# A Mamba layer followed by a mixture of experts: halved scans, separate h1 and h2 steps, and the last two experts weighed on ScalarE and added on GpSimd

## The edit

- A unit's scan of 1024 elements becomes two of 512, `scan0` (first state of the pair) and `scan1`, each with its own semaphore. `decay` is split in the same way. `decay0` now goes to a single PSUM bank, `decay_bank`, which is filled for one unit at a time; `decay1` keeps a ring of 8 buffers in SBUF. `turn` waits for the half that it reads.
- `h12` is split into `h1` and `h2`, which share a ring of 3 PSUM banks in place of two rings of 2; the fourth bank is `decay_bank`.
- For the last two experts ScalarE writes `eo_bank` times the weight to a new buffer `far` (`weigh`), and GpSimd adds `far` to `o` (`gather`). VectorE's `ev` keeps the shared expert and the first six.
- `du` is written over softplus's buffer `soft`; the ring `hb` has 8 buffers in place of 4, `s` 4 in place of 3.
- All orders are new. In ScalarE's order the table is switched 20 times per turn, before 16 times. There is a new part `a`, one turn later than `b`; h1, h2 and w3 of a tile now stand in the parts `c` and `b` in TensorE's order, before in `d` and `c`.

```diff
@@ -51,50 +51,58 @@
-HB_RING = 4
+HB_RING = 8
...
-S_RING = 3
+S_RING = 4
+H_RING = 3
...
-TABLE_OF = {"soft": "natural_log_exp_and_others", "decay": "natural_log_exp_and_others",
+TABLE_OF = {"soft": "natural_log_exp_and_others", "decay0": "natural_log_exp_and_others",
+            "decay1": "natural_log_exp_and_others",
...
-EV_STEPS = 1 + E * TT
+FAR = 2
+EV_STEPS = 1 + (E - FAR) * TT
...
-c:load_cur.0 c:bbc.4.5.6.7 d:b_out.0 d:bbc.0.1.2.3 m:load_x.0 b:store.0
+e:load_x.0 b:load_cur.0 c:bbc.3.4.5.6.7 d:b_out.0 d:bbc.0.1.2 a:store.0
...
-c:w3.1 c:h12.6 c:w3.2 d:wi_res.0 c:w3.3 d:turn.8 c:h12.7 d:turn.9 c:h12.8 c:w3.4 d:turn.10 c:w3.5 c:h12.9
-d:turn.11 c:w3.6.7 d:wi_res.1 d:turn.12 c:h12.10 d:turn.13.14 c:w3.8.9.10 e:xT.0 c:w3.11 c:h12.11.12 e:wi.0
-d:turn.15 c:w3.12 c:h12.13 d:turn.16.17 e:wi.1 d:turn.18 c:w3.13.14 c:h12.14.15 d:turn.19 c:w3.15 e:bt.0
-d:turn.20.21 c:h12.16.17 d:turn.22 e:dz.0 c:h12.18 d:turn.23 c:w3.16.17.18.19 d:turn.24 e:dz.1 c:h12.19.20
-d:turn.25 c:w3.20.21 d:turn.26.27.28.29.30.31 c:w3.22 d:yT.0 c:w3.23 d:yT.1 c:h12.21 c:w3.24.25.26.27 c:h12.22
-d:wo.0 c:h12.23 e:turn.0 e:ct.0 c:w3.28 e:turn.1 c:w3.29.30.31 e:turn.2 d:x1T.0 c:w3.32.33.34.35 d:h12.0
-e:turn.3 d:h12.1 e:turn.4 d:h12.2 e:turn.5 d:h12.3 e:turn.6 d:h12.4 e:turn.7 d:gate.0 d:w3.0 d:h12.5
+d:wi_res.0 b:h1.9 b:w3.8 d:turn.6 b:w3.9.10 b:h1.10 b:h2.10 d:wi_res.1 b:h1.11 b:w3.11 e:xT.0 b:h2.11 d:turn.7.8
+b:h2.12 b:h1.12.13 b:w3.12.13 d:turn.9 b:h2.13 d:turn.10 b:w3.14.15 e:wi.0 d:turn.11 b:h1.14 d:turn.12 b:h1.15
+b:h2.14 d:turn.13 b:w3.16 b:h2.15.16 b:h1.16.17 b:w3.17 d:turn.14 e:wi.1 b:w3.18 b:h1.18 b:h2.17.18 d:turn.15
+b:w3.19 b:h1.19 d:turn.16 b:h2.19 d:turn.17 e:bt.0 b:h1.20 b:w3.20 b:h2.20 b:w3.21 d:turn.18 b:w3.22.23
+d:turn.19 b:h1.21 e:dz.0 b:h1.22 b:w3.24.25.26.27 e:dz.1 b:h2.21 d:turn.20 b:h2.22 d:turn.21 b:h2.23 c:x1T.0
+b:h1.23 d:turn.22 b:w3.28 d:turn.23 b:w3.29 d:turn.24 b:w3.30 d:turn.25 b:w3.31 d:turn.26 c:h1.0 c:h2.0
+d:turn.27 c:h1.1 b:w3.32 d:turn.28.29 c:h2.1.2 d:turn.30 c:h1.2 d:turn.31 b:w3.33 c:h1.3 b:w3.34 d:yT.0 b:w3.35
+e:turn.0 c:h1.4 d:yT.1 c:h2.3.4 e:ct.0 e:turn.1 c:h2.5 c:gate.0 c:h1.5 e:turn.2 c:h1.6 e:turn.3 c:w3.0.1.2.3
+c:h1.7 d:wo.0 c:h2.6 c:w3.4.5.6.7 c:h1.8 c:h2.7.8.9 e:turn.4.5
...
-c:silu.7.8 d:decay.8.9.10.11 c:silu.9.10 d:wi_res.1 e:xT.0 c:silu.11.12.13 e:wi.0 d:decay.12.13 c:silu.14 e:wi.1
-c:silu.15 e:bt.0 c:silu.16 d:decay.14 c:silu.17.18 d:decay.15 e:zb.0.1 e:soft.0 c:silu.19.20 e:decay.0.1.2.3.4
-c:silu.21 e:decay.5 c:silu.22.23 m:xn.0 e:first.0.1 d:x1n.0 d:x1T.0 d:xh.0 d:silu.0.1.2.3 e:ud.0.1 d:silu.4
-e:decay.6.7 d:silu.5.6 d:gate_exp.0 e:wi_res.0
+d:decay0.11 e:wi.1 b:silu.18 d:decay0.12 b:silu.19 e:bt.0 b:silu.20 d:decay0.13.14 d:decay1.14.15 d:decay0.15
+e:zb.0 b:silu.21.22 e:zb.1 e:soft.0 c:x1T.0 b:silu.23 c:xh.0 b:weigh.0 c:silu.0.1 e:decay0.0 e:decay1.0.1.2
+e:decay0.1 c:silu.2 m:xn.0 c:silu.3.4 e:decay0.2 b:weigh.1 e:first.0.1 e:decay0.3 c:silu.5.6 e:decay0.4
+e:decay1.3 c:gate_exp.0 e:decay1.4.5.6 e:decay0.5 c:silu.7.8 e:decay1.7 e:decay0.6 e:decay1.8 e:wi_res.0
+c:silu.9.10 e:wi_res.1 c:silu.11 e:decay0.7 m:xT.0 e:ud.0.1 c:silu.12.13 e:decay0.8 e:decay1.9.10.11 e:decay0.9
+c:silu.14.15 m:wi.0 d:x1n.0 c:silu.16.17 e:decay0.10 e:decay1.12.13
...
-c:ev.0 c:ginv.0 d:sum.8 c:gated.7 d:sum.9 d:scan.6 d:sum.10 d:scan.7 c:gated.8 c:ev.1 d:sum.11.12 c:gated.9
-d:sum.13 c:gated.10 d:scan.8.9 c:ev.2 c:gated.11 d:sum.14 c:gated.12 d:sum.15 c:gated.13 d:sum.16.17 d:scan.10
-d:sum.18 d:scan.11 c:gated.14 d:sum.19 c:gated.15 d:sum.20.21 c:ev.3 c:gated.16 d:scan.12.13 d:sum.22.23
-c:gated.17.18 c:ev.4 d:scan.14.15 d:sum.24.25.26.27.28.29.30.31 c:gated.19 d:z.0 c:ev.5 d:z.1 e:scan.0
-c:gated.20.21 c:ev.6 e:scan.1 d:x1.0 c:gated.22 e:c.0 c:gated.23 e:scan.2 c:ev.7 f:ln.0 d:xl.0 e:scan.3 e:sum.2
-d:gated.0 e:sum.3 c:ev.8 d:gated.1 e:sum.4 d:gated.2 e:sum.5 d:gated.3 e:sum.6 e:scan.4 d:gated.4 d:gate.0
-e:scan.5 d:gated.5.6 e:sum.7
+d:scan1.4.5.6 b:gated.10.11 b:ev.2 d:sum.7.8 d:scan0.7 b:gated.12 d:sum.9 b:gated.13 d:sum.10 d:scan0.8 d:sum.11
+b:ev.3 d:sum.12 d:scan0.9 b:gated.14.15 d:scan1.7.8 b:gated.16 d:scan1.9 d:scan0.10 d:sum.13 b:gated.17 d:sum.14
+d:scan0.11 d:sum.15 b:gated.18 d:sum.16 b:ev.4 d:sum.17 d:scan0.12 d:scan1.10 b:gated.19.20 d:scan0.13 d:sum.18
+b:ev.5 d:scan0.14 d:scan1.11.12 d:sum.19 b:ev.6 d:scan1.13.14 b:gated.21 d:sum.20.21 d:scan1.15 d:sum.22.23
+b:gated.22 d:sum.24 c:xl.0 d:sum.25 b:gated.23 d:sum.26 d:scan0.15 d:sum.27 c:gated.0 d:sum.28.29 e:scan0.0
+c:gated.1 d:sum.30.31 e:scan0.1 c:gated.2 d:z.0 e:scan1.0 d:z.1 e:scan1.1 e:c.0 c:gated.3.4 e:scan0.2 c:gate.0
+e:scan0.3 c:gated.5 e:sum.2.3 c:ev.0 e:scan0.4 d:x1.0 c:gated.6 e:scan1.2 f:ln.0 e:scan1.3 c:ginv.0 e:scan0.5
+c:gated.7 c:ev.1 e:sum.4.5 c:gated.8 e:scan0.6 e:sum.6 c:gated.9
...
-c:dbu.15 d:delta.0 d:du.0 d:dbu.0.1 c:ymul.0 d:dbu.2 c:rstd1.0 d:dbu.3.4 m:rstd.0 d:dbu.5.6 c:gem.0 d:dbu.7
-c:w.0 d:dbu.8.9.10.11.12.13.14
+d:dbu.8.9.10 c:rstd1.0 d:dbu.11.12.13.14.15 m:rstd.0 e:delta.0 e:du.0 e:dbu.0.1.2 b:gather.0 e:dbu.3 d:ymul.0
+b:gather.1 e:dbu.4.5 c:gem.0 e:dbu.6 c:w.0 e:dbu.7
...
@@ -119,7 +127,7 @@
-    SHIFT = {"f": 1, "m": 0, "e": -1, "d": -2, "c": -3, "b": -4}
+    SHIFT = {"f": 1, "m": 0, "e": -1, "d": -2, "c": -3, "b": -4, "a": -5}
     USED = {part for engine in steps for part, _, _ in steps[engine]}
...
@@ -182,11 +190,11 @@
-        du = sb("du", [P, NH, TOK])
+        du = soft
...
-        decay = sb("decay", [P, DA_RING, GN, TOK])
+        decay = sb("decay", [P, DA_RING, TOK])
...
@@ -218,17 +226,18 @@
+        far = sb("far", [P, TT, P])
...
-        h1_bank = [bank(f"h1_{i}") for i in range(2)]
-        h2_bank = [bank(f"h2_{i}") for i in range(2)]
+        h_bank = [bank(f"h_{i}") for i in range(H_RING)]
+        decay_bank = bank("decay_bank")
...
-        consts, blank = sem("consts"), sem("blank")
+        consts, blank, bank_blank = sem("consts"), sem("blank"), sem("bank_blank")
...
@@ -373,7 +385,7 @@
                     elif step == "store":
-                        sp_eng.wait_ge(ev_done, count(turn, EV_STEPS, EV_STEPS))
+                        sp_eng.wait_ge(gathered, count(turn, FAR, FAR))
                         carry_waits(sp_eng)
...
@@ -452,8 +464,17 @@
                         wait_before(pool, ev_done, turn, EV_STEPS, 0)
+                        wait_before(pool, weighed, turn, FAR * TT, 0)
                         pool.tensor_tensor(w[:, :, :], gem[:, :, :],
                                            ginv[:, :].unsqueeze(2).broadcast_to((P, TT, E)), ALU.mult).then_inc(w_ready, 1)
+
+                    elif step == "gather":
+                        if arg == 0:
+                            pool.wait_ge(ev_done, count(turn, EV_STEPS, EV_STEPS))
+                        else:
+                            pool.wait_ge(gathered, count(turn, FAR, arg))
+                        pool.wait_ge(weighed, count(turn, FAR * TT, TT * (arg + 1)))
+                        pool.tensor_tensor(o[:, :, :], o[:, :, :], far[:, :, :], ALU.add).then_inc(gathered, 1)
...
@@ -534,8 +556,9 @@
                         wait_before(act, delta_ready, turn, 1, 0)
-                        wait_before(act, du_ready, turn, 1, 0)
-                        wait_before(act, decay_ready, turn, NS * NH, 0)
+                        wait_before(act, dbu_ready, turn, NU, 0)
+                        for i in range(GN):
+                            wait_before(act, decay_ready[i], turn, NU, 0)
                         act.wait_ge(side_full, side_index(j, parts, part, "dz", arg))
...
@@ -544,15 +567,23 @@
                         act.activation(soft[:, :, :], soft[:, :, :], ACT.Ln, bias=one[:, :]).then_inc(soft_steps, 1)
-                    elif step == "decay":
+                    elif step in ("decay0", "decay1"):
+                        i = int(step[-1])
                         grp, h = divmod(arg, NH)
                         act.wait_ge(delta_ready, count(turn, 1, 1))
-                        wait_before(act, scanned, turn, NU, arg - DA_RING + 1)
-                        for i in range(GN):
-                            act.activation(
-                                decay[:, arg % DA_RING, i, :].rearrange("p (b t) -> p b t", t=SEQ)[:, :, 1:],
-                                delta[:, h, :].rearrange("p (b t) -> p b t", t=SEQ)[:, :, 1:],
-                                ACT.Exp, scale=a_sb[:, h, GN * grp + i:GN * grp + i + 1]).then_inc(decay_ready, 1)
+                        wait_before(act, scanned[i], turn, NU, arg if i == 0 else arg - DA_RING + 1)
+                        dst = decay_bank[:, :] if i == 0 else decay[:, arg % DA_RING, :]
+                        act.activation(dst.rearrange("p (b t) -> p b t", t=SEQ)[:, :, 1:],
+                                       delta[:, h, :].rearrange("p (b t) -> p b t", t=SEQ)[:, :, 1:],
+                                       ACT.Exp, scale=a_sb[:, h, GN * grp + i:GN * grp + i + 1]).then_inc(decay_ready[i], 1)
+                    elif step == "weigh":
```

(70 more changed lines are left out.)

## What the kernel has to compute

```python
def attn(x):                                  # a Mamba block, state of 16 per channel, 256 channels
    u, res = split(x @ W_in); u = silu(u)
    delta = softplus(u @ W_delta + b_delta)
    Bm, Cm = u @ W_B, u @ W_C
    A = -exp(A_log)
    def step(h, (d_t, B_t, C_t, u_t)):        # over the 256 tokens of a sequence
        h = exp(d_t[..., None] * A) * h + d_t[..., None] * B_t[:, None, :] * u_t[..., None]
        return h, einsum('bdn,bn->bd', h, C_t)
    y = scan(step, 0, ...) + u * D_param
    return (y * silu(res)) @ W_out

def ffn(x):                                   # 8 experts of 341 hidden units, 4 chosen per token, one shared
    gate = x @ Wg.T + routing_bias
    weights = softmax over the top 4 of gate, 0 elsewhere
    out = swiglu(x, Ws1, Ws2, Ws3)            # swiglu: (silu(x @ W1.T) * (x @ W2.T)) @ W3.T
    for e in range(8): out += weights[:, e] * swiglu(x, W1[e], W2[e], W3[e])
    return out

x = x + attn(layernorm(x))
x = x + ffn(layernorm(x))
```

## Where the time went without the edit

| | before |
|---|---|
| time, median of 3 runs | 1651.7 us |
| the profiled execution, its time | 1652.92 us |
| its span | 1650.2 us |
| mean granted TensorE clock | 0.969 |
| TensorE busy | 1482.1 us (90%) |
| VectorE busy | 1478.1 us (90%) |
| ScalarE busy | 1116.9 us (68%) |
| GpSimd busy | 953.1 us (58%) |

### Its profile

One profiled execution on the slowest core, in us unless ns is written; L12 is line 12 of the kernel. 1 busy time (PEld: TensorE's weight loads), 2 busy tenths in 40 slices (PEclk: granted clock), 3 DMA queues, 4 the chain that ended last, 5 costly groups with the idle time before them and its releaser, 6 DMA issues. The chain is left out here.

```text
span 1650.2 us, 29548 instructions
## 1 busy us (share of the span) xinstructions
PE 1482.1 (90%) x9216; PEld 1216.3 (74%) x9216; DVE 1478.1 (90%) x2755; ACT 1116.9 (68%) x1611; POOL 953.1 (58%) x477
## 2 busy tenths in 40 slices
PE   3254999999999999999999999999999999999898
PEld 0133878787887778787777878777787878878687
DVE  0797999999999999999999999999999998999943
ACT  3444787776778687676868757686876777776431
POOL 2766566575756566484656648465664747475310
PEclk9576999999999999999999999999999999999999
DMA  4211012121111112110111211012121110212000
GB/s 147 100 52 51 27 53 71 52 69 45 46 37 59 64 52 71 52 57 15 57 64 52 71 52 57 15 58 64 52 71 52 58 45 22 65 53 65 1 8 7
DMA packets 50451, 86.87 MB, mean 53 GB/s; under 512 B 4647, under 2 KB 32804, under 8 KB 50340
## 3 DMA queue, kind: packets, MB, share of 16 engines
q1 hardware_dynamic: 50340, 85.66, 15.9%
HBM read 80.93 MB, written 4.72 MB: 52 GB/s over the span
## 5 line engine op out<-in xcount | busy, mean ns | idle before, releaser
L440 POOL TENSOR_TENSOR hb<-du,bbc 128x1024 f32<-128x1024 f32 x256 | 721.9, 2834 | 432.4 <-PE turn L802 431.8
L617 DVE TENSOR_TENSOR_SCAN hb<-decay,hb 128x1024 f32<-128x1024 f32 x256 | 613.0, 2411 | 10.9 <-POOL hb L440 10.6
L847 PE MATMUL eo_bank<-w_sb,gated 128*128 128x128 f32 x3840 | 482.6, 276 | 2.2 <-DVE o L706 2.2
L847 PEld LDWEIGHTS eo_bank<-w_sb,gated 128*128 128x128 f32 x3840 | 459.8, 192 | 17.2 <-issue 10.3
L802 PE MATMUL turn<-ident,hb 128*128 128x128 f32 x2048 | 321.0, 285 | 112.9 <-DVE hb L617 55.2
L563 ACT ACTIVATE s<-h 128x512 f32<-128x512 f32 x384 | 224.5, 598 | 280.1 <-PE h L838 258.5
L630 DVE SCALAR_TENSOR_TENSOR acc<-turn,c_sb,acc 128x256 f32<-128x256 f32 x960 | 405.0, 475 | 8.9 <-PE turn L802 5.2
L802 PEld LDWEIGHTS turn<-ident,hb 128*128 128x128 f32 x2048 | 246.9, 146 | 218.8 <-issue 79.0
L552 ACT ACTIVATE decay<-delta,a_sb 128x510 f32<-128x510 f32 x512 | 325.5, 711 | 8.0 <-POOL delta L428 6.7
L490 ACT ACT_TABLE_LOAD x247 | 316.9, 1283 | 4.4
L694 DVE TENSOR_TENSOR gated<-h,s 128x512 f32<-128x512 f32 x384 | 258.3, 680 | 38.2 <-PE eo_bank L847 20.0
(11 more groups left out here) (81 smaller groups left out, 1186.9 us busy)
## 6 DMA issues: line engine op xcount, KB each, us to landing
bbc<-b_rows SPq DMA_DIRECT2D x128, 512.0 KB, 4.8
x_in<-x_dram SPq DMA_DIRECT2D x16, 256.0 KB, 2.8
x_cur<-x_dram SPq DMA_DIRECT2D x16, 256.0 KB, 3.0
out_dram<-o SPq DMA_DIRECT2D x16, 256.0 KB, 2.4
gated<-w_all_dram SPq DMA_DIRECT2D x2, 1534.5 KB, 7.3
w_sb<-w_all_dram SPq DMA_DIRECT2D x5, 192.0 KB
b_rows<-cbT SPq DMA_DIRECT2D x16, 32.0 KB, 1.6
w_in_sb<-w_in_dram SPq DMA_DIRECT2D x1, 256.0 KB, 3.1
```

Source lines behind the costliest of these rows:

```text
L440: pool.tensor_tensor(hb[:, arg % HB_RING, :, :], du[:, h, :].unsqueeze(1).broadcast_to((P, GN, TOK)), bbc[:, r, :].rearrange("p (n t) -> p ...
L617: dve.tensor_tensor_scan(states, decay[:, arg % DA_RING, :, :].rearrange("p n t -> p (n t)"), states, 0.0, ALU.mult, ALU.add).then_inc(sca ...
L847: mm = pe.matmul(eo_bank[:, blk * P:(blk + 1) * P], gated[:, k % GATED_RING, blk * P:(blk + 1) * P], w3_sb[:, pair, :], start=(n == 0), st ...
```

## A guess before measuring

TensorE and VectorE together were taken to bound the steady part. 2 us saved for each of 16 tiles, 15 us lost at the ends: 1651.7 - 32 + 15 = 1635 us, range 1600 to 1668 with 8 in 10.

## Timing with the edit

The edit saved 3.1% of the run time.

The changed kernel takes 1602.2 us (median of 4 runs, 1596.9 to 1605.4) against 1652.9 us for the kernel before (median of 4): a ratio of 0.969, 95% interval 0.9655 to 0.9724, 50.7 us less. The profiled spans are 1650.2 and 1598.9 us.

The account below looks back on a forecast made before the run.

Parts of the forecast that it names:

- about 1 us of waiting saved per tile: Steady part: waits before TensorE's transposes, half of them behind scans, get spread; about 1 us saved for each tile.
- VectorE ends 0.5 to 1.5 us lower: VectorE per tile: two experts leaving save about 2.7 us, 16 more scan starts cost 1 to 2.4 us.
- 60 to 150 ns for each added start: VectorE's scans: each of 16 more scan starts per tile costs 60 to 150 ns, 1 to 2.4 us together.
- The deeper pipeline costs 15 us at the ends: Filling and draining: a tile's experts come over half a turn later, so more filling lacks expert work; 15 us lost.
- The way to a slower kernel: One decay0 bank, three h banks: ScalarE late by 1.5 us per tile cancels the steady gain, 1668 us; slower given 0.30.
- Four more table loads and the weighings on ScalarE: ScalarE: four more loads of 1283 ns and eight weighings, about 8 us per tile, held by its 26% idle time.

## Afterwards

### Why the prediction was right in direction and wrong in size

- **Forecast:** 1635 us, 17 us gained: 32 us in the steady part, 15 us lost at the ends. **Measured:** 1602.2 us, 50.7 us gained: 81.6 us in the steady part (95.35 to 90.25 us per tile), 30.3 us lost at the ends. The range down to 1600 us held it, only just.
- **The step that failed is "about 1 us of waiting saved per tile".** It was 3.2 us: TensorE's idle time fell from 4.4 to 1.2 us per tile, VectorE's from 4.6 to 1.4. The kind of waiting was named rightly, the waits before the transposes. But the forecast read 112.9 us of them over the whole span, filling and draining included, and took about 1 us per tile without working it out. In the 1000 us of the steady part they were 34.2 us, 3.3 us per tile, and all of them went; 12.0 us came back before the products that make h1. The rows on idle time already showed 4.5 us per engine, and there was no ground for taking only a quarter of it.
- **The other 1.9 us per tile is shorter busy time on both engines**, against the 0.5 to 1.5 us forecast for VectorE. On TensorE it is no saved work (576 and 577 matmuls per tile) but mostly pauses that are gone: TensorE paused 11.5 times per tile before and 2.4 times after, and by an estimate from the rows some 0.16 us of the last matmul's record sticks out at each pause, 1.5 us per tile together.
- **The main cause of the 50.7 us is this lost waiting in the steady part, and the runs put it down to the new orders together with the half scans.** First halves run early and read their factors from PSUM, second halves are put off to where VectorE has time. With whole scans at the first halves' places the kernel took 1960.0 us, and with the experts put back besides 1924.3 us; with every second half right behind its first half 1877.5 us. Scans did not get cheaper: 16 times 2372 ns are 38.0 us per tile before, 40.1 us after. These runs disturb orders that were made for separate halves, and halving in the orders of before took 1727.5 us. So they show that the gain needs both, not how much of it each gives.
- **The reason for the PSUM bank was missing from the prediction altogether.** With the first halves' factors in SBUF, and the experts on VectorE, the kernel took 1770.6 us, where the same with the PSUM bank took 1605.6 us. A scan with factors and states in SBUF and a GpSimd product over SBUF exclude each other. The trace of before already shows it:

```profile
L617 DVE TENSOR_TENSOR_SCAN hb<-decay,hb x168: 2260/2281/3744, 402.1 to 1397.9; 128x1024 f32<-128x1024 f32 x168
L440 POOL TENSOR_TENSOR hb<-du,bbc x167: 2353/2407/4464, 399.0 to 1393.4; 128x1024 f32<-128x1024 f32 x167
```

  Scans have a median of 2281 ns but go up to 3744 ns; GpSimd's hb products have a shortest of 2353 ns, go up to 4464 ns and have a mean of 2808 ns. With factors in PSUM no first half is above 1225 ns, and the products' mean is 2427 ns. The Trainium skill, SBUF — State Buffer, section "Who interferes with whom", says that a VectorE instruction with two SBUF inputs contends with a GpSimd instruction that reads SBUF, and one with at most one SBUF input, outside the two-port modes, does not; by that rule moving one operand to PSUM is enough. The traces agree: 1866 ns per first half from SBUF, 1213 ns from PSUM. Against the kernel before, though, the bank saves VectorE next to nothing: stretched scans cost it 16 times 91 ns, 1.5 us per tile, before, and 1.3 us after, in second halves. What the bank does is keep early first halves from costing 10.4 us more per tile.
- **"VectorE ends 0.5 to 1.5 us lower" since two experts leave it** was no part of what decided, and as far as the forecast of a gain rested on it, the right direction was luck. With the experts put back the kernel took 1605.6 us, 3.4 us more than 1602.2 us, 0.3 us per tile. The eight instructions were priced at 2.7 us by their records, but these overlap: four of them start 1.03 us before the next instruction does, so they give 2.1 us. Of that, 1.3 us per tile goes into second halves that wait for hb products, 1293 ns in place of 1209 ns. And TensorE, busy 89.1 of 90.25 us, bounds the tile as well.
- **"60 to 150 ns for each added start"** holds at its lower end for the scan itself: with the factors in SBUF a first half that starts at 699.99 us is followed at 701.12 us, 1.13 us later; in the kernel before a whole scan that starts at 698.87 us is followed at 701.05 us, 2.18 us later; 2 x 1.13 - 2.18 = 0.08 us. But halving alone, in the old orders, took 1727.5 us, as scans stretched by GpSimd rose from 1.5 to 6.8 us per tile.
- **"The deeper pipeline costs 15 us at the ends"** had the right sign and half the size: 30.3 us. The first gate comes 44.6 us later (224.3 against 179.7 us), and TensorE meanwhile runs at the lower clock longer, a granted 0.67 against 0.88 in the 50 us from 150.
- **The way to a slower kernel**, that ScalarE comes late over the one decay bank and the three h banks and costs 1.5 us per tile, did not come true: ScalarE waits 53.6 us of 1000 for the decay bank and has more than that to spare (busy 851 us). The three h banks are now nearly all of TensorE's idle time, 12.0 of 12.8 us of 1000, 1.1 us per tile.
- **Four more table loads and the weighings on ScalarE** fit as forecast: 6.6 us more busy time per tile against some 8 us, 297 loads against 247.

What stays open: how the 5.1 us per tile split between the new orders, the eight hb buffers, the split of h1 and h2 over three shared banks, the half scans and the PSUM operand when each is added to the kernel before. The split of h1 and h2 was never undone alone. Eight hb buffers in the old orders took 1811.6 us, but with half the factor buffers, which became the limit. The old orders leave no PSUM bank for the factors, so first halves from PSUM in them were not tried; the runs show only that the new kernel needs both its placing (18.8 us per tile) and its PSUM operand (10.5 us per tile).

### What to carry to other kernels

Before moving work between VectorE and GpSimd, compare the median of an operation with its longest: here a duration that was sometimes longer by up to the other engine's instruction was a wait in disguise, and putting one of two SBUF operands into PSUM removed it for the scans that had it. Where two engines are each busy 95% and idle in turn, take the idle time of both in the steady part as a first measure of what a better order can give; here 4.4 us of idle time per tile stood against 5.1 us gained. Smaller pieces to place are no gain by themselves: half scans without a new order cost 4.6%, and the new order with whole scans 16% to 18%, against the kernel before. A deeper pipeline pays its ends once, so weigh them against the number of tiles: here 5.1 us times 16 against 30 us.

### What the runs showed of the hardware that was not expected

- A scan with both operands in SBUF and a GpSimd product wait for each other's end, in either order. Stretched scans of 512 elements end 1.08 us after the end of GpSimd's product. Scans of 512 elements of 1.21 us were recorded with up to 3.39 us, products of 2.35 us with up to 4.46 us. With one operand in PSUM the scan's longest was 1225 ns.
- A scan of 512 elements takes 1210 ns from either memory when undisturbed (medians 1206 to 1226 ns from SBUF in the runs where most are undisturbed, 1209 to 1214 ns from PSUM).
- With TensorE and VectorE this busy, changing a part without a new order for it was dear: seven of the eight variants were slower than the kernel before, by 74 to 306 us. Only the one that put the experts back on VectorE kept the gain.
